# Expert rows scattered without accumulation into a scratch array, and a last pass that loads and adds them

## What was changed

`put` writes each weighted row plainly to an array `y_dram` with a place of its own: N rows for the first choices, N rows for the second, and a spare row for each unused row of a block. Its wait for the put before is gone; VectorE still waits for the put two blocks back before it writes the same buffer. x1 is no longer stored ahead of the expert blocks. A new last pass runs when all puts have landed: SyncE's queue loads the first choices and ScalarE's queue the second, in 13 pieces of 256 rows each, into the space of the expert weights `w1` and `w2`; VectorE adds both to x1 piece by piece, and SyncE stores each sum to `out`. The index list gets a second form (`target_i`), at four more VectorE steps.

```diff
-TABLE = {..., "uses": TOP * TILES, "row": 1, "spare": BLOCKS}
+TABLE = {..., "uses": TOP * TILES, "row": 1, "spare": 1}
...
+        y_back = [w[:, :, :, :, :].rearrange("p a e k n -> p (a e k n)").bitcast(F32)[:, 0:TILES * D].rearrange(
+            "p (t d) -> p t d", t=TILES) for w in (w1, w2)]
...
+        def load_y(engine, k):
+            for c in range(CHUNKS):
+                engine.dma_start(y_back[k][:, c * 2:c * 2 + 2, :],
+                                 y_dram[k * N + c * C:k * N + (c + 1) * C].rearrange("(u p) d -> p u d", p=P)).then_inc(y_in[k][c], 16)
...
-            sp.dma_start(out[0:N].rearrange("(t p) d -> p t d", p=P), x1[:, :, :]).then_inc(x1_stored, 16)
...
+            sp.wait_ge(all_stored, 1)
+
+            load_y(sp, 0)
+            for c in range(CHUNKS):
+                sp.wait_ge(summed, c + 1)
+                sp.dma_start(out[c * C:(c + 1) * C].rearrange("(u p) d -> p u d", p=P),
+                             x1[:, c * 2:c * 2 + 2, :]).then_inc(stored, 16)
+            sp.wait_ge(stored, 16 * CHUNKS)
...
-            g.wait_ge(x1_stored, 32)
...
             def put(n):
-
                 g.wait_ge(y_ready, n + 1)
-                if n:
-                    g.wait_ge(y_stored[(n - 1) % 2], 32 * ((n - 1) // 2 + 1))
                 for h in range(2):
-                    g.indirect_dma_start(out[:, :], bass.IndirectOffsetOnAxis(ap=source_i[:, n * 2 + h:n * 2 + h + 1], axis=0),
-                                         y[n % 2][:, h, :], None, compute_op=ALU.add).then_inc(y_stored[n % 2], 16)
+                    g.indirect_dma_start(y_dram[:, :], bass.IndirectOffsetOnAxis(ap=target_i[:, n * 2 + h:n * 2 + h + 1], axis=0),
+                                         y[n % 2][:, h, :], None).then_inc(y_stored[n % 2], 16)
...
             for u in range(2):
                 g.wait_ge(y_stored[u], 16 * BIG)
+            g.sem_inc(all_stored, 1)
...
-            link(v.scalar_tensor_tensor(node[:, 1], facts_ps[:, 0], 0.5, table("spare"), ALU.is_lt, ALU.mult))
+            link(v.tensor_scalar(node[:, 1], facts_ps[:, 0], 0.5, None, ALU.is_lt))
+            link(v.tensor_scalar(node[:, 2], table("blocks"), float(P), table("spare"), ALU.mult, ALU.add))
+            link(v.tensor_tensor(node[:, 1], node[:, 1], node[:, 2], ALU.mult))
             link(v.tensor_tensor(node[:, 0], node[:, 0], node[:, 1], ALU.add))
-            link(v.tensor_scalar(source_i[:, :], node[:, 0], 0.0, N + C - 1.0, ALU.max, ALU.min))
+
+            link(v.tensor_scalar(target_i[:, :], node[:, 0], 0.0, TOP * N + BLOCKS * P - 1.0, ALU.max, ALU.min))
+            link(v.tensor_scalar(node[:, 1], node[:, 0], N - 0.5, float(-N), ALU.is_gt, ALU.mult))
+            link(v.tensor_tensor(node[:, 0], node[:, 0], node[:, 1], ALU.add))
+            link(v.tensor_scalar(source_i[:, :], node[:, 0], 0.0, N + P - 1.0, ALU.max, ALU.min))
...
+            for c in range(CHUNKS):
+                a, y0, y1 = (rows_[:, c * 2:c * 2 + 2, :] for rows_ in (x1, *y_back))
+                v.wait_ge(y_in[0][c], 16)
+                v.tensor_tensor(a, a, y0, ALU.add).then_inc(both, 1)
+                v.wait_ge(both, c + 1)
+                v.wait_ge(y_in[1][c], 16)
+                v.tensor_tensor(a, a, y1, ALU.add).then_inc(summed, 1)
...
             over_blocks(a, blocks)
+            a.wait_ge(all_stored, 1)
+            load_y(a, 1)
...
-        "uses": np.tile(np.arange(TILES) + 1, TOP), "row": i[:, None], "spare": N + P + i[:, None] + np.arange(BLOCKS) % 2 * P,
+        "uses": np.arange(TOP * TILES) + 1, "row": i[:, None], "spare": TOP * N + P + i[:, None],
...
-    out = nc.dram_tensor("out", (N + C, D), F32, kind="ExternalOutput").ap()
+    out = nc.dram_tensor("out", (N, D), F32, kind="ExternalOutput").ap()
```

More of the change, by code:

```diff
@@ L54 @@
 assert BIG % 2 == 0
-TABLE = {"upper": P, "rows": P, "blocks": BLOCKS, "multiples": CHUNKS, "uses": TOP * TILES, "row": 1, "spare": BLOCKS}
+TABLE = {"upper": P, "rows": P, "blocks": BLOCKS, "multiples": CHUNKS, "uses": TOP * TILES, "row": 1, "spare": 1}
 TABLES = sum(TABLE.values())
@@ L785, in _, with mix @@
             over_pairs(pe, pair_of_steps)
-def mix(nc, x, att_dram, xn_dram, table_values, w_o, gw1, gb1, gw2, gb2, we1, be1, we2, be2, eye, before, out):
+def mix(nc, x, att_dram, xn_dram, y_dram, table_values, w_o, gw1, gb1, gw2, gb2, we1, be1, we2, be2, eye, before, out):
     with ExitStack() as ctx:
@@ L865, in mix @@
         facts = xT_or_facts[:, 0:TOP * TILES * 4 * BLOCKS].rearrange("p (j a b) -> p j a b", a=4, b=BLOCKS)
-        node = sb("node", [P, 2, BLOCKS], F32)
+        node = sb("node", [P, 3, BLOCKS], F32)
         source_i = sb("source_i", [P, BLOCKS], I32)
+        target_i = sb("target_i", [P, BLOCKS], I32)
         block_weight = sb("block_weight", [P, BLOCKS], F32)
@@ L871, in mix @@
         y = [stage2[:, u, :, :].rearrange("p k n -> p (k n)")[:, 0:2 * D].rearrange("p (h d) -> p h d", h=2) for u in range(2)]
-        zeros = sb("zeros", [P, 2 * D], F16)
+        y_back = [w[:, :, :, :, :].rearrange("p a e k n -> p (a e k n)").bitcast(F32)[:, 0:TILES * D].rearrange(
+            "p (t d) -> p t d", t=TILES) for w in (w1, w2)]
+        zeros = sb("zeros", [P, D], F16)
         takenT = attT[:, :, :].rearrange("p u (h a k n) -> p u h a k n", h=2, a=2, k=KT)
@@ L903, in mix @@
         rows_stored = [sem("rows_stored0"), sem("rows_stored1")]
-        spare_set, zeroed, x1_stored = sem("spare_set"), sem("zeroed"), sem("x1_stored")
+        spare_set, zeroed, y_in, all_stored = sem("spare_set"), sem("zeroed"), [[sem(f"y_in{k}_{c}") for c in range(CHUNKS)] for k in range(TOP)], sem("all_stored")
         tables_in, tables_half = sem("tables_in"), sem("tables_half")
@@ L909, in mix @@
         y_stored = [sem(f"y_stored{u}") for u in range(2)]
-        biased_done = sem("biased_done")
+        biased_done, summed = sem("biased_done"), sem("summed")
+        both, stored = sem("both"), sem("out_stored")
         hid_done, gelu_done, hid_hi, hid_lo, y_done, y_ready = (
@@ L959, in _ @@
             sp.wait_ge(zeroed, 1)
[L960 to L963, removed]
+            sp.dma_start(xn_dram[N:N + P].rearrange("p (a n) -> p a n", a=2),
+                         zeros[:, :].unsqueeze(1).to_broadcast([P, 2, D])).then_inc(spare_set, 16)
             for i in range(2):
@@ L1182, in _ @@
             facts_ps = map_ps.rearrange("p (a b) -> p a b", a=4)
-            link(v.tensor_scalar(node[:, 0], facts_ps[:, 2], 1.0, None, ALU.mult))
-            link(v.tensor_tensor(block_weight[:, :], node[:, 0], facts_ps[:, 3], ALU.add))
+            link(v.tensor_scalar(node[:, 2], facts_ps[:, 2], 1.0, None, ALU.mult))
+            link(v.tensor_tensor(block_weight[:, :], node[:, 2], facts_ps[:, 3], ALU.add))
             link(v.tensor_scalar(node[:, 0], facts_ps[:, 0], float(P), float(-P), ALU.mult, ALU.add))
             link(v.tensor_tensor(node[:, 0], node[:, 0], facts_ps[:, 1], ALU.add))
-            link(v.scalar_tensor_tensor(node[:, 1], facts_ps[:, 0], 0.5, table("spare"), ALU.is_lt, ALU.mult))
+            link(v.tensor_scalar(node[:, 1], facts_ps[:, 0], 0.5, None, ALU.is_lt))
+            link(v.tensor_scalar(node[:, 2], table("blocks"), float(P), table("spare"), ALU.mult, ALU.add))
+            link(v.tensor_tensor(node[:, 1], node[:, 1], node[:, 2], ALU.mult))
             link(v.tensor_tensor(node[:, 0], node[:, 0], node[:, 1], ALU.add))
-            link(v.tensor_scalar(source_i[:, :], node[:, 0], 0.0, N + C - 1.0, ALU.max, ALU.min))
+            link(v.tensor_scalar(target_i[:, :], node[:, 0], 0.0, TOP * N + BLOCKS * P - 1.0, ALU.max, ALU.min))
+            link(v.tensor_scalar(node[:, 1], node[:, 0], N - 0.5, float(-N), ALU.is_gt, ALU.mult))
+            link(v.tensor_tensor(node[:, 0], node[:, 0], node[:, 1], ALU.add))
+            link(v.tensor_scalar(source_i[:, :], node[:, 0], 0.0, N + P - 1.0, ALU.max, ALU.min))
             v.sem_inc(node_done, 1)
@@ L1402, in gat_moe @@
         attend(nc, adj, adj_t, eye, q_dram, K, K2, V, spare, att_dram)
-    xn_dram = nc.dram_tensor("xn_dram", [N + C, 2 * D], F16, kind="Internal").ap()
-    mix(nc, x, att_dram, xn_dram, table_values, w_o, gw1, gb1, gw2, gb2, we1, be1, we2, be2, eye, before, out)
+    xn_dram = nc.dram_tensor("xn_dram", [N + P, 2 * D], F16, kind="Internal").ap()
+    y_dram = nc.dram_tensor("y_dram", [TOP * N + BLOCKS * P, D], F32, kind="Internal").ap()
+    mix(nc, x, att_dram, xn_dram, y_dram, table_values, w_o, gw1, gb1, gw2, gb2, we1, be1, we2, be2, eye, before, out)
 def kernel(**inputs):
```

## What the kernel has to compute

```python
x = x + attention(layernorm(x), adj)                 # x1 in the kernel
xf = layernorm(x)
gate_weights = softmax(relu(xf @ gw1 + gb1) @ gw2 + gb2)
top_w, top_idx = top_k(gate_weights, 2)
top_w = softmax(top_w)
combine = zeros((T, 8)).at[arange(T)[:, None], top_idx].add(top_w)
for e in range(8):
    h = gelu(xf @ we1[e] + be1[e])                   # 256 -> 512
    y = h @ we2[e] + be2[e]                          # 512 -> 256
    out = out + combine[:, e:e + 1] * y
return x + out
```

## Baseline

| | |
|---|---|
| median of 3 runs | 2538.96 us (2538.34 to 2539.85) |
| the profiled execution, its time | 2542.73 us |
| its span in the profile | 2541.1 us |
| busy: PE / DVE / ACT / POOL | 2182.7 / 1961.4 / 1775.0 / 571.1 us |

### Profiler output for the unedited kernel

One profiled execution on the slowest core, in us unless ns is written; L12 is line 12 of the kernel. 1 busy time (PEld: TensorE's weight loads), 2 busy tenths in 40 slices (PEclk: granted clock), 3 DMA queues, 4 the chain that ended last, 5 costly groups with the idle time before them and its releaser, 6 DMA issues. The chain is left out here.

```text
span 2541.1 us, 76920 instructions
## 1 busy us (share of the span) xinstructions
PE 2182.7 (86%) x23837; PEld 1755.5 (69%) x23838; DVE 1961.4 (77%) x4517; ACT 1775.0 (70%) x2572; POOL 571.1 (22%) x510
## 2 busy tenths in 40 slices
PE   3959999999999999999999999999999955438884
PEld 2627777777777777777777777777777744327663
DVE  4638899889998899889998899889899848553332
ACT  2448888888887888788887888788887733314331
POOL 2001111111111111111111111111111148017885
PEclk9979999999999999999999999999999978569897
DMA  5762322333222332233232322232231153516664
GB/s 140 172 180 67 91 78 76 82 87 85 78 83 77 91 80 74 78 91 85 75 85 78 89 74 81 78 91 82 73 90 34 26 200 138 160 42 105 108 106 62
DMA packets 189577, 233.51 MB, mean 92 GB/s; under 512 B 78160, under 2 KB 147792, under 8 KB 189136
## 3 DMA queue, kind: packets, MB, share of 16 engines
q1 hardware_dynamic: 174032, 204.88, 30.1%
q0 software_dynamic: 15360, 26.22, 5.3%
HBM read 134.31 MB, written 29.88 MB: 65 GB/s over the span
## 5 line engine op out<-in xcount | busy, mean ns | idle before, releaser
L641 ACT ACTIVATE prob<-scores 128x768 f32<-128x768 f32 (+1 forms) x832 | 725.7, 872 | 164.4 <-PE scores L714 140.8
L555 DVE TENSOR_TENSOR prob_hl<-prob,prob_hl 128x768 f16<-128x768 f32 (+1 forms) x728 | 751.1, 1032 | 9.5 <-ACT prob_hl L643 9.4
L712 PE MATMUL scores<-Q,K 128*128 (+1 forms) x2704 | 741.7, 274 | 14.6 <-issue 4.8
L713 PE MATMUL scores<-Q,K 128*128 128x256 f16 x2704 | 740.1, 274 | 0.0
L643 ACT ACTIVATE prob_hl<-scores 128x768 f16<-128x768 f32 (+1 forms) x832 | 727.6, 874 | 2.1 <-PE outp L730 2.1
L542 DVE CUSTOM_DVE_ANT_0 ring<-ring,mask 128x512 f32<-128x512 f32 (+1 forms) x784 | 498.9, 672 | 136.3 <-PE ring L691 127.5
L728 PE MATMUL outp<-V,prob_hl 128*128 (+1 forms) x5408 | 588.3, 222 | 2.5 <-DVE prob_hl L555 2.1
L691 PE MATMUL ring<-K,Q 128*128 (+2 forms) x1456 | 492.0, 371 | 93.9 <-DVE blockmax L542 46.0
L730 PE MATMUL outp<-V,prob_hl 128*128 (+1 forms) x5408 | 566.4, 194 | 0.0
L728 PEld LDWEIGHTS outp<-V,prob_hl 128*128 128x128 f16 x5408 | 494.0, 98 | 14.4 <-DVE prob_hl L555 3.0
L730 PEld LDWEIGHTS outp<-V,prob_hl 128*128 128x128 f16 x5408 | 484.9, 99 | 20.3
(11 more groups left out here) (174 smaller groups left out, 2082.3 us busy)
## 6 DMA issues: line engine op xcount, KB each, us to landing
K<-K SPq DMA_DIRECT2D x104, 416.0 KB, 3.9
stage<-in_adj SPq DMA_DIRECT2D x97, 416.0 KB, 3.3
stage<-in_adj_t SPq DMA_DIRECT2D x97, 416.0 KB, 4.1
stage<-in_we POOLq DMA_DIRECT2D x16, 512.0 KB, 5.0
q_dram<-qk SPq DMA_DIRECT2D x52, 128.0 KB, 2.4
K<-qk SPq DMA_DIRECT2D x52, 128.0 KB, 2.5
Q<-q_dram SPq DMA_DIRECT2D x104, 64.0 KB, 3.3
att_dram<-att SPq DMA_DIRECT2D x52, 128.0 KB, 2.2
```

What stands on the lines that cost most here:

```text
L555: v.tensor_tensor(prob_hl[:, g % 2, LO, 0:cols], prob[:, g % 2, 0:cols], prob_hl[:, g % 2, HI, 0:cols], ALU.subtract).then_inc(lo_done, 1)
L641: a.activation(prob[:, g % 2, 0:cols], scores[:, g % 2, 0:cols], ACT.Exp)
L712: pe.matmul(o, K[:, h, t * P:(t + 1) * P], Q[:, parity, h, :], start=True, stop=False)
L713: pe.matmul(o, K2[:, u, t * P:(t + 1) * P], Q2[:, u, :], start=False, stop=False)
```

## On the chip

The kernel now needs 1.7% less time.

The changed kernel takes 2498.03 us (median of 4 runs, 2492.39 to 2500.12) where the kernel before took 2539.4 us in the same comparison: a ratio of 0.9831, with a 95% interval from 0.9818 to 0.9844, or 41 us less. Its profiled execution has a span of 2495.3 us, before 2541.1 us.

A forecast was written before the change was run, and what follows sets the result against it. GpSimd's instructions were taken to bound the expert loop, then TensorE after the change. 2539 - 44 (loop) + 35 (last pass) + 1 (index steps) = 2531 us, taken as 2529 for late-landing old writes; range 2511 to 2552 us.

The forecast's parts named there:

- Two terms of the sum: Expert loop's saving, 33 x 1.33 = 44 us, and the added last pass, about 35 us.
- The plain put costs GpSimd what a gather costs: Expert loop: a plain put was expected to take 1.0 us, like a take, as both move 128 rows of 1 KB.
- TensorE needs 6.1 us per block and becomes the limit at about 6.0 us: Expert loop: 24 matmuls of 117 ns and 24 of 139 ns make 6.1 us; TensorE then limits a block to about 6.0 us.
- The term of the sum: Expert loop: shorter blocks save 33 x 1.33 = 44 us over 33 intervals, all on the path.
- After the change TensorE is the limit and GpSimd, at 5.2 us, is not: Changed expert loop: GpSimd would need about 5.2 us per block, so TensorE sets the block at about 6.0 us.
- GpSimd's own instructions set the pace before, 7.1 us of the 7.33 us: Old expert loop: two puts, two takes and issue gaps take GpSimd 7.1 us of each 7.33 us block.
- The last pass costs about 35 us on the path, 33 us net: After the last put: reading 6.8 MB and writing 3.4 MB adds about 35 us; late-landing old writes lowered 2531 to 2529 us.
- The added index steps cost 1 us: Index list: the steps added for its second form were expected to cost about 1 us.
- The rival, a plain put that still costs 1.6 us and a time of 2551 us: Expert loop: block 6.6 us, loop saves only 24 us; no chance of its own, slower overall got 0.27.

## Review

### Why the prediction was right in its direction and wrong in its size

The forecast was 10 us faster, to 2529 us; measured were 41 us, to 2498 us. Its mechanism holds: the accumulating put was the cost, and a last pass gives part of the gain back. Two terms of the sum were mis-sized, both to the same side; the larger is the time that TensorE needs for a block.

- **Main cause: accumulating puts held a block at 7.3 us, plain ones let it run at 5.2 us.** A put is the indirect DMA with which GpSimd scatters half a block's rows. Over 33 blocks the change took 70.2 us off the time from the first put to the last. In the changed kernel, accumulation put back without the wait for the put before made it 2546.0 us, with that wait 2564.4 us; the wait put back alone, between plain puts, left it at 2501.2 us.
- **The plain put costs GpSimd what a gather costs: right.** Forecast 1.0 us, measured 1.00 us; four such instructions and four gaps of 0.3 us make 5.2 us. That it stays at 1.00 us depends on the order in time: with a third of the second layer's matmuls left out the plain put took 1.21 us on average.
- **TensorE needs 6.1 us per block and becomes the limit at about 6.0 us: this step failed.** Measured 5.24 us. The 6.1 us were busy time by groups, 24 matmuls of 117 ns and 24 of 139 ns, from a stretch in which TensorE was waiting, and that was too much in two ways. The first: some of it was run at a lower clock. The second layer's 24 matmuls took 2.8 us in some blocks and over 4.2 us in others, as these lines of the kernel before show (start us, us, engine, line, count, idle time before):

```profile
2350.19 4.24 PE L1366 MATMUL proj<-w,hid_hl 128*128 x24 [2.19 <-DVE hid_hl L1197]
...
2357.12 2.78 PE L1366 MATMUL proj<-w,hid_hl 128*128 x24
...
2364.93 4.46 PE L1366 MATMUL proj<-w,hid_hl 128*128 x24 [2.32 <-DVE hid_hl L1197]
...
2379.76 2.81 PE L1366 MATMUL proj<-w,hid_hl 128*128 x24 [2.07 <-DVE hid_hl L1197]
```

  The long ones came after a wait of 2 us, but so did the last one shown, which is short. The granted clock tells them apart (stretch and its length in us, busy us of PE, PEld, which is TensorE's weight load, DVE, ACT and POOL with instructions in brackets, granted clock, DMA share, GB/s):

```profile
2350.00:2360.00 10.00, 9.81 (x74) 7.92 (x75) 3.00 (x6) 3.35 (x6) 8.28 (x6) 0.83 0.71 116
2360.00:2370.00 10.00, 7.68 (x56) 6.02 (x55) 3.85 (x7) 2.71 (x6) 7.93 (x7) 0.83 0.62 113
2370.00:2380.00 10.00, 7.66 (x70) 6.38 (x67) 3.17 (x6) 4.78 (x10) 8.17 (x6) 1.00 0.57 90
```

  It was 0.83 in the windows of 10 us that hold the long ones, between the two levels of 1.2 and 2.4 GHz (0.50 and 1.00), and 1.00 in the window from 2370 to 2380 us. The second way: the groups overlap. These two of the kernel after follow each other, and the second starts 2.62 us after the first, though the first is shown with 2.78 us:

```profile
2352.02 2.78 PE L1394 MATMUL proj<-w,hid_hl 128*128 x24
...
2354.64 2.78 PE L1385 MATMUL hid_ps<-attT,w 128*128 128x256 f16 x24
```

  Of the 0.9 us too much per block some 0.55 us are the slower matmuls (139 ns, now 116 ns) and some 0.35 us the overlap (116 ns shown, 109 ns when the time of a stretch without idle time is divided by its matmuls). In the changed kernel's loop TensorE never waits, the clock is 1.00 from 2300 to 2450 us, and 460 matmuls fill 50 us, 108.7 ns each, so that 48 take 5.2 us. The trace agrees with the Trainium skill, "TensorE: Matmul & The Clock Gate", section "Wait — 56ns, not 53.3ns?", which gives the matmul's columns over 2.4 GHz plus about 2.5 ns when warm: an estimate of 109.2 ns for 256 columns by the Trainium skill. The term of the sum came out at 33 x 2.11 = 70 us where 33 x 1.33 = 44 us were forecast. The two profiled executions lie 45.8 us apart, 36 us more than the forecast's 10, and this term is 26 of them.
- **After the change TensorE is the limit and GpSimd, at 5.2 us, is not: half right.** A third of the second layer's matmuls left out changed nothing for the better (2503.7 us), and half of the puts left out changed hardly anything (2496.2 us); both together gave 2472.7 us. Two limits of about 5.2 us lie on each other.
- **GpSimd's own instructions set the pace before, 7.1 us of the 7.33 us: nearly.** With accumulating puts and no wait in the changed kernel, GpSimd was full at 6.8 us per block; with the wait for the put's landing a block took 7.3 us.
- **The last pass costs about 35 us on the path, 33 us net: sized 8 us too high in its net effect.** From the start of the last put to the end the changed kernel takes 33.5 us, so the pass itself was sized right within 2 us. But the kernel before also had 8.5 us there, of which the forecast took off only 2. Net it is 25.0 us. That the pass is set by its transfers was right in the main: without the two loads and the additions the kernel took 2478.0 us.
- **The added index steps cost 1 us: about right.** There are five more of them by the trace, not four. From the first index step to the first gather it is 2.1 us before (2263.00 to 2265.11 us) and 3.4 us after (2260.19 to 2263.57 us). In the whole time this is lost, since the stretch ahead of it varies from run to run: the first put starts 0.6 us earlier after than before.
- **The rival, a plain put that still costs 1.6 us and a time of 2551 us, did not occur:** the longest plain put of the changed kernel took 1.01 us.

### What to carry to other kernels

An engine that waits in the profile can show more busy time per unit of work than it needs. Before it is taken as the next limit, its cost is read from a stretch where it runs without a wait, as the time from one start to the next (here 2.62 us for 24 matmuls, and not the 4.2 us that they were shown with elsewhere). In this kernel an accumulating scatter cost the issuing engine more and landed later than a plain one, so a plain scatter to separate places and a streaming pass that adds them can win even with 10 MB of extra traffic at the end. When taking work off the limiting engine gains nothing, take it off the next one as well before calling the limit something else.

### What was not expected of the hardware

GpSimd's indirect DMAs are held while VectorE runs its subtraction of two SBUF operands (1.22 us, the low half of hidden). Lines of the kernel before, and then of the kernel after:

```profile
2354.47 1.22 DVE L1197 TENSOR_TENSOR hid_hl<-hid,hid_hl 128x1024 f16<-128x1024 f32 x1
2354.60 2.58 POOL L1041 DMA_INDIRECT out<-stage,source_i  x1 [0.50 <-DVE stage L1207]
...
2357.49 1.58 POOL L1041 DMA_INDIRECT out<-stage,source_i  x1 [0.30 <-issue]
```

```profile
2292.13 1.23 DVE L1215 TENSOR_TENSOR hid_hl<-hid,hid_hl 128x1024 f16<-128x1024 f32 x1 [3.95 <-ACT hid_hl L1300]
...
2292.35 1.85 POOL L1045 DMA_INDIRECT stage<-xn_dram,source_i  x1 [0.30 <-issue]
```

The subtraction ends at 2355.69 us and the accumulating put that began within it at 2357.18 us, 1.49 us later, where one that did not begin within a subtraction took 1.55 to 1.64 us in all. The gather after the change ends 0.84 us after the subtraction's end (2293.36 us), where it otherwise takes some 0.97 us. The two are no exceptions: in the trace before, 29 of the 68 puts began within a subtraction, and each ended 1.42 to 1.50 us after its end; in the trace after no put did, but 28 gathers, and each ended 0.84 to 0.87 us after it. So an instruction that begins within the subtraction seems to wait for its end. This is why the put's time in the trace before was 1.55 to 2.59 us and 1.93 us on average: of the 0.93 us that the put became cheaper, some 0.6 us are the accumulation itself and the rest is this waiting. It fits the put that became 1.21 us long with fewer matmuls. That TensorE's pace keeps the puts out of the subtraction in the changed kernel is a reading, and no run isolates it; if so, part of the gain is luck of the timing. The Trainium skill, "SBUF — State Buffer", section "Who interferes with whom", says that a VectorE instruction with two SBUF inputs contends with a GpSimd instruction that reads SBUF; the trace agrees for indirect DMAs, with these 1.49 and 0.84 us behind the subtraction's end.

The accumulating put costs GpSimd at least 1.55 us and the plain one 0.97 us, for the same 128 rows of 1 KB. The last plain put landed after 2.41 us; the accumulating ones of the kernel before took 4.4 us in its chain, and still 3.6 to 5.2 us near the end, when no gathers ran beside them. The last pass moved 352, 388 and 414 GB/s with loads in pieces of 1, 2 and 4 KB.
